# Row halves, a third score bank and moved copies in a 32-head cross-attention stage

**Profile.** One profiled execution on the slowest core, in us unless ns is written; L12 is line 12 of the kernel. 1 busy time (PEld: TensorE's weight loads), 2 busy tenths in 40 slices (PEclk: granted clock), 3 DMA queues, 4 the chain that ended last, 5 costly groups with the idle time before them and its releaser, 6 DMA issues. The chain is left out here.

```text
span 804.8 us, 13314 instructions
## 1 busy us (share of the span) xinstructions
PE 716.4 (89%) x4826; PEld 464.7 (58%) x4826; DVE 577.6 (72%) x1117; ACT 425.7 (53%) x888; POOL 198.6 (25%) x298
## 2 busy tenths in 40 slices
PE   5999989999999999999746569999489999879997
PEld 3555666666676766666422435566344444468886
DVE  5578678686767768677489855575669999665665
ACT  4558754544636454462659555555356666533322
POOL 2423010303113030321317124220121111362450
PEclk9999999999999999999979679999859999969999
DMA  4725432120211112010052016220110323303111
GB/s 121 188 67 159 152 73 69 51 56 25 79 26 56 30 51 75 6 44 14 15 162 49 9 28 176 68 55 2 32 31 22 88 64 88 113 2 107 60 46 53
DMA packets 50272, 52.50 MB, mean 65 GB/s; under 512 B 10116, under 2 KB 40900, under 8 KB 50100
## 3 DMA queue, kind: packets, MB, share of 16 engines
q1 hardware_dynamic: 49574, 51.32, 23.3%
q10 hardware_dynamic: 634, 0.33, 0.2%
HBM read 26.84 MB, written 2.04 MB: 36 GB/s over the span
## 5 line engine op out<-in xcount | busy, mean ns | idle before, releaser
L427 DVE TENSOR_REDUCE a_nm<-ps 128x2 f32<-128x512 f32 (+1 forms) x112 | 75.3, 688 | 28.1 <-PE ps L723 19.4
L2500 DVE TENSOR_REDUCE x_nm<-ps 128x2 f32<-128x512 f32 x128 | 84.9, 686 | 12.4 <-PE ps L2641 10.1
L2585 ACT ACTIVATE x_pt<-ps 128x1024 f32<-128x1024 f32 x64 | 62.5, 1021 | 34.6 <-PE ps L2669 33.9
L1537 PE MATMUL ps<-m_xp,m_mp 128*128 128x512 f32 x288 | 75.4, 398 | 1.0 <-DVE m_wr L1227 1.0
L1408 ACT ACTIVATE m_junk<-ps,m_nm 128x256 bf16<-128x256 f32 x128 | 58.7, 485 | 22.7 <-DVE m_nm L1244 22.7
L1191 POOL TENSOR_SCALAR fw<-fw,finv 128x256 f32<-128x256 f32 x24 | 11.7, 486 | 216.3 <-PE ps L1615 216.3
L2641 PE MATMUL ps<-kx,a_qs 96*128 96x256 bf16 x256 | 53.1, 296 | 8.1 <-DMA a_qs<-a_ks 6.4
L1537 PEld LDWEIGHTS ps<-m_xp,m_mp 128*128 128x128 f32 x288 | 50.8, 188 | 14.7 <-issue 5.3
L3069 PE MATMUL ps<-x_xp,x_wp 128*128 128x512 f32 x216 | 55.2, 406 | 0.0
L1207 DVE TENSOR_TENSOR m_qcs<-ps,mw_tab 64x512 f32<-64x512 f32 x64 | 44.0, 688 | 7.3 <-PE ps L1537 4.2
L1214 DVE TENSOR_TENSOR m_qcs<-ps,mw_tab 128x512 f32<-128x512 f32 x64 | 41.1, 684 | 7.5 <-PE ps L1537 7.2
(11 more groups left out here) (306 smaller groups left out, 1687.3 us busy)
## 6 DMA issues: line engine op xcount, KB each, us to landing
a_qs<-a_parts SPq DMA_DIRECT2D x48, 128.0 KB
a_ks<-a_parts SPq DMA_DIRECT2D x48, 128.0 KB
m_q<-m_qs SPq DMA_DIRECT2D x32, 128.0 KB
x_gb<-scr_g SPq DMA_DIRECT2D x8, 512.0 KB, 3.6
fw<-in_f_w SPq DMA_DIRECT2D x12, 256.0 KB
a_qs<-a_ks SPq DMA_DIRECT2D x48, 64.0 KB
mw_wq<-in_m_wq SPq DMA_DIRECT2D x8, 256.0 KB, 2.9
mw_wo<-in_m_wo SPq DMA_DIRECT2D x8, 256.0 KB, 2.7
```

The source lines that it names most:

```text
L427: dve.tensor_reduce(dst, src, AX.X, ALU.max, negate=True).then_inc(mx_done.sem, 1)
L1537: mm = pe.matmul(c.ps[:, QB_BANKS[k], :], mp[:, p % 2, w, dt, tile * P:(tile + 1) * P], xp[:, x, dt, half_cols(half)], start=((dt, w, x) = ...
L2500: dve.tensor_reduce(nm[:, n % ITEMS, QT * u:QT * u + QT], c.ps[:, u % 2, :].rearrange("p (t k) -> p t k", t=QT), AX.X, ALU.max, negate=Tru ...
L2585: act.activation(pt[:, n % 2, kt, :], c.ps[:, 2 + 2 * kt:4 + 2 * kt, :].rearrange("p b n -> p (b n)"), ACT.Exp, scale=SCALE).then_inc(exp_ ...
```

**Starting point.**

| what | before |
|---|---|
| median of 3 runs | 805.69 us (805.66 to 806.32) |
| the profiled execution, its own time | 806.62 us |
| its span in the trace | 804.8 us |
| TensorE (PE) busy | 716.4 us, 89% |
| VectorE (DVE) busy | 577.6 us, 72% |
| ScalarE (ACT) busy | 425.7 us, 53% |
| mean granted TensorE clock | 0.949 |
| the stage in the trace | from 572.3 to about 705 us |

**Computes.**

```python
def _layernorm(x, axis=-1, eps=1e-05):
    m = jnp.mean(x, axis=axis, keepdims=True)
    v = jnp.var(x, axis=axis, keepdims=True)
    return (x - m) / jnp.sqrt(v + eps)

def _L1_xattn_ref(q, k, v):          # B, S, E = 4, 256, 256; k and v: 4 x 256 x 64
    QH, KVH = (32, 8)
    D = E // QH
    G = QH // KVH
    b, s, _ = q.shape
    qh = q.reshape(b, s, KVH, G, D).transpose(0, 2, 3, 1, 4)
    kh = k.reshape(b, s, KVH, D).transpose(0, 2, 1, 3)
    vh = v.reshape(b, s, KVH, D).transpose(0, 2, 1, 3)
    scale = 1.0 / jnp.sqrt(jnp.float32(D))
    scores = jnp.einsum('bkgsd,bktd->bkgst', qh, kh) * scale
    attn = jax.nn.softmax(scores, axis=-1)
    out = jnp.einsum('bkgst,bktd->bkgsd', attn, vh)
    return out.transpose(0, 3, 1, 2, 4).reshape(b, s, E)

x = x + _L1_xattn_ref(_layernorm(x, axis=-1), ctx_512, ctx_512)
```

**Modification.**

- The stack of keys and queries has 48 rows (50 with the shift rows) instead of 96 (98). Units of queries lie alternately in partitions 0 to 49 and 64 to 113, and the keys are stored in both places. The ring holds six units instead of three. The zero rows are gone.
- In the steady loop, the two 256-column score matmuls of an item enclose one 512-column transposed score matmul of the item four behind it, which lies in the other row half.
- Scores go to three banks in turn (0, 1, 7) from item LAG on, instead of two.
- ScalarE, not VectorE, copies the value products out.
- The maxima of two items are turned by one pair of matmuls, copied out at once (16 rows) and sent by one DMA; LAG is 5 instead of 4, and TLAG 4 instead of 3.
- In the loop both value products stand behind the four units of scores.

```diff
-    GROUPS, S_ROWS, T_ROWS, HD = 8, 96, 98, 8
+    GROUPS, S_ROWS, T_ROWS, HD = 8, 48, 50, 8
+    BASES = (0, 64)
...
-    LAG, TLAG = 4, 3
-    MAXR = 8
+    LAG, TLAG = 5, 4
+    MAXR = 16
...
-        def queries(rows, n, h, count=1):
-            return qx[rows, n // 4 % RINGS, 4 * (n % 4) + h:4 * (n % 4) + h + count, :]
+        def own_rows(n, first, last):
+
+            base = BASES[n // 4 % 2]
+            return slice(base + first, base + last)
+
+        def queries(n, first, last, h, count=1):
+            at = n % 4 * 4 + h
+            return qx[own_rows(n, first, last), n // 8 % RINGS, at:at + count, :]
+
+        def score_bank(n, u):
+
+            i = 4 * n + u
+            return i % 2 if n < LAG else (0, 1, 7)[(i - 4 * LAG) % 3]
+
+        def max_bank(m):
+
+            return c.ps[0:MAXR, 7, 0:SEQ] if 2 * m < TLAG else c.ps[0:MAXR, 6, SEQ:2 * SEQ]
...
                 for n in range(TLAG, N):
-                    max_rows_in(n)
+                    if n % 2 == 0:
+                        max_rows_in(n // 2)
...
-                        if step == 0:
-                            sp.wait_ge(st_done.sem, st_done.at(8 * (k - RINGS + 1)))
+                        if step == 0 and k >= 2 * RINGS:
+                            sp.wait_ge(st_done.sem, st_done.at(8 * (k - 2 * RINGS + 1)))
...
-                def outputs(n):
-                    b, g = place(n)
-                    dve.wait_ge(av_done.sem, av_done.at(n + 1))
-                    if b >= 2 and g == 0:
-                        dve.wait_ge(dense_out.sem, dense_out.at(64 * (b - 1)))
-                    dve.tensor_scalar(av[:, b % 2, g, :], c.ps[:, 6, 0:SEQ], 1.0, None, ALU.mult)\
-                        .then_inc(out_done.sem, 1)
...
+                def outputs(n):
+                    b, g = place(n)
+                    act.wait_ge(av_done.sem, av_done.at(n + 1))
+                    if b >= 2 and g == 0:
+                        act.wait_ge(dense_out.sem, dense_out.at(64 * (b - 1)))
+                    act.activation(av[:, b % 2, g, :], c.ps[:, 6, 0:SEQ], ACT.Copy).then_inc(out_done.sem, 1)
...
                 for n in range(N - 1):
                     exponentials(n + 1, 0)
-                    if n + TLAG < N:
-                        max_rows(n + TLAG)
                     exponentials(n + 1, 1)
+                    if n % 2 and n + TLAG < N:
+                        max_rows((n + TLAG) // 2)
+                    outputs(n)
+                outputs(N - 1)
...
+                def may_score(n, u):
                     if u == 0 and n % 4 == 0:
                         pe.wait_ge(part_in[n // 4].sem, part_in[n // 4].at(16 * TERMS))
-                    if n > 0 or u > 1:
-                        pe.wait_ge(mx_done.sem, mx_done.at(4 * n + u - 1))
+                    i = 4 * n + u
+                    if i == 4 * LAG + 2:
+                        pe.wait_ge(mt_done.sem, mt_done.at(TLAG // 2))
+                    elif i > 4 * LAG + 2:
+                        pe.wait_ge(mx_done.sem, mx_done.at(i - 2))
+                    elif i > 1:
+                        pe.wait_ge(mx_done.sem, mx_done.at(i - 1))
+
+                def score(n, u, qt):
+                    b, g = place(n)
+                    return pe.matmul(c.ps[:, score_bank(n, u), qt * SEQ:(qt + 1) * SEQ],
+                                     queries(n, 0, S_ROWS, u).squeeze(1)[:, qt * P:(qt + 1) * P],
+                                     kx[own_rows(n, 0, S_ROWS), g, seq_cols(b)], start=True, stop=True)
...
+                def side_by_side(n, u, n_t, kt, h):
+
+                    may_score(n, u)
+                    if h == 0:
+                        may_score_t(n_t, kt)
+                    score(n, u, 0)
+                    mm = score_t(n_t, kt, h)
+                    if h:
+                        mm.then_inc(st_done.sem, 1)
+                    score(n, u, 1).then_inc(s_done.sem, 1)
...
                 for n in range(N - LAG):
-                    scores(n + LAG, 0)
-                    scores_t(n + 1, 0)
-                    scores(n + LAG, 1)
+                    side_by_side(n + LAG, 0, n + 1, 0, 0)
+                    side_by_side(n + LAG, 1, n + 1, 0, 2)
+                    side_by_side(n + LAG, 2, n + 1, 1, 0)
+                    side_by_side(n + LAG, 3, n + 1, 1, 2)
                     product(n, 0)
-                    max_transpose(n + TLAG)
-                    scores(n + LAG, 2)
                     product(n, 1)
-                    scores(n + LAG, 3)
-                    scores_t(n + 1, 1)
+                    if n % 2 and n + TLAG < N:
+                        max_transpose((n + TLAG) // 2)
```

More of the change, by code:

```diff
@@ L1870, in _ @@
                         .then_inc(w_in, 16)
-                keys.clear(sp)
+                sp.wait_ge(keys.made.sem, 1)
                 alibi.moves(sp, keys)
@@ L2193, in open @@
         self.turnable = sb("ordered", [P, TT, CTX])
-        self.ones, self.zeros = sb("ones", [P, TOK], BF16), sb("zeros", [P, TOK], BF16)
+        self.ones = sb("ones", [P, TOK], BF16)
         self.full, self.rest, self.parts = sb("full", [CTX, TOK]), sb("rest", [CTX, TOK]), sb("parts", [CTX, 3, TOK], BF16)
@@ L2225, in constants @@
         pool.memset(self.ones[:, :], 1.0).then_inc(self.made.sem, 1)
[L2226 to L2233, removed]
     def remainder(self, pool):
@@ L2245, in send @@
     def send(self, sp):
+        for base in self.BASES:
+            sp.dma_start(self.kx[base + self.S_ROWS:base + self.T_ROWS, :, :],
+                         self.ones[0:2, :].unsqueeze(1).broadcast_to([2, self.GROUPS, TOK])).then_inc(self.sent.sem, 16)
         for part, done in enumerate((self.hi_done, self.mid_done, self.lo_done)):
@@ L2249, in send @@
                 if p == part:
[L2250 to L2253, removed]
+                    for base in self.BASES:
+                        sp.dma_start(self.kx[base + term:base + self.S_ROWS:TERMS, :, :], self.parts[:, part, :])\
+                            .then_inc(self.sent.sem, 16)
+        sp.wait_ge(self.sent.sem, 16 * 2 * (TERMS + 1))
 def cross_attention(c, keys):
@@ L2266, in cross_attention @@
     N = BATCH * GROUPS
-    S_ROWS, T_ROWS = keys.S_ROWS, keys.T_ROWS
+    S_ROWS, T_ROWS, BASES = keys.S_ROWS, keys.T_ROWS, keys.BASES
     UNITS = N // 4
-    LAG, TLAG = 4, 3
-    MAXR = 8
+    LAG, TLAG = 5, 4
+    MAXR = 16
     SCALE = 8.0 ** -0.5
@@ L2292, in cross_attention @@
         one8 = sb("one8", [P, 4 * QT])
-        nm, nms = sb("nm", [P, ITEMS, 4 * QT]), sb("nms", [P, ITEMS, 2, 4 * QT], BF16)
-        mT = sb("mT", [MAXR, ITEMS, SEQ], BF16)
+        nm, nms = sb("nm", [P, ITEMS, 4 * QT]), sb("nms", [P, ITEMS // 2, 2, 2, 4 * QT], BF16)
+        mT = sb("mT", [MAXR, ITEMS // 2, SEQ], BF16)
         rec, on = sb("rec", [P, 2, HEADS]), sb("on", [P, 2, DIM])
@@ L2307, in cross_attention @@
         part_in = [c.counter(f"at_in{k}") for k in range(UNITS)]
-        m_in = [c.counter(f"at_m{i}") for i in range(ITEMS)]
+        m_in = [c.counter(f"at_m{i}") for i in range(ITEMS // 2)]
         s_done, mx_done = c.counter("at_s"), c.counter("at_mx")
@@ L2368, in slot_values, with half_max, shift_rows @@
             return bank[:, :, :, 0:HD], bank[:, :, :, HD:HD + 1].squeeze(3)
-        def shift_rows(n):
-            return queries(slice(S_ROWS, T_ROWS), n, 0, 4)
+        def half_max(n, low):
+            return nms[:, n // 2 % (ITEMS // 2), low, n % 2, :]
+        def shift_rows(m):
+            return queries(2 * m, S_ROWS, T_ROWS, 0, 8)
         with nc.Block() as block:
@@ L2381, in send, with max_rows_in @@
                         if p == part:
[L2382 to L2387, removed]
+                            sp.dma_start(qx[BASES[k % 2] + term:BASES[k % 2] + S_ROWS:TERMS, k // 2 % RINGS, :, :],
+                                         parts[:, dt, part, seq_cols(b)]).then_inc(part_in[k].sem, 16)
+                def max_rows_in(m):
+                    i = m % (ITEMS // 2)
+                    sp.wait_ge(mt_done.sem, mt_done.at(m + 1))
+                    sp.dma_start(shift_rows(m), mT[:, i, :]).then_inc(m_in[i].sem, 16)
                 gate_in = c.counter("x_gate_in")
@@ L2438, in split_maxima @@
                     pool.wait_ge(mx_done.sem, mx_done.at(4 * (n + 1)))
-                    pool.tensor_tensor(nms[:, n % ITEMS, 0, :], nm[:, n % ITEMS, :], one8[:, :], ALU.mult)\
+                    pool.tensor_tensor(half_max(n, 0), nm[:, n % ITEMS, :], one8[:, :], ALU.mult)\
                         .then_inc(nh_done.sem, 1)
                     pool.wait_ge(nh_done.sem, nh_done.at(n + 1))
-                    pool.tensor_tensor(nms[:, n % ITEMS, 1, :], nm[:, n % ITEMS, :], nms[:, n % ITEMS, 0, :],
+                    pool.tensor_tensor(half_max(n, 1), nm[:, n % ITEMS, :], half_max(n, 0),
                                        ALU.subtract).then_inc(nl_done.sem, 1)
@@ L2500, in maxima @@
                         dve.tensor_reduce(nm[:, n % ITEMS, QT * u:QT * u + QT],
```

(110 more changed lines are left out.)

**Estimate beforehand.** VectorE was taken to bound the steady stretch, at 2.74 us without the copy, ScalarE just below. An 8.4 us item gain against about 3 us of fill was taken as 6 us, giving 799.5 us, range 793 to 811.

**After the run.** New time over old: 0.9966, so close to no change.

| kernel | median | ratio to before, 95% interval |
|---|---|---|
| before | 805.67 us (12 runs, 804.93 to 808.08) | 1 |
| after | 803.89 us (12 runs, 801.06 to 805.31) | 0.9966 [0.9954, 0.9979] |

The change makes the kernel faster by 1.8 us, 0.34%. Forecast were 799.5 us and a gain of 6 us, so the direction was right and the size was not.

The account below looks back on a forecast made before the run.

Parts of the forecast that it names:

- VectorE sets the pace: four maxima of 686 ns and a copy of 415 ns, 3.16 us.: Steady stretch before the change: VectorE limits each item at 3.16 us; without the copy it needs 2.74 us.
- 2.85 us per item, a gain of 0.31 us on 27 items, 8.4 us.: Steady stretch after the change: near-equal engine loads plus about 0.1 us of handshakes give 2.85 us per item, gaining 8.4 us.
- ScalarE, for which the forecast had 2.58 us: Steady item: two exponentials, the moved copy and half a copy of maxima take ScalarE 2.58 us, just below VectorE.
- The row halves may run at the same time, 1.76 us falling towards 0.9.: TensorE's score pairs: 1.76 us per item, falling towards 0.9 us if the row halves really overlap.
- The longer lag costs about 3 us of fill.: Fill of the stage: the lag grows by one item, costing about 3 us more, partly at the low clock.
- 6 us as the sum.: Whole change: 8.4 us gained on steady items against about 3 us of fill, taken as 6 us in sum.
- the tail that it names: End of the stage: the added tail item costs about a steady item, little lost; outputs queue behind exponentials there.
- The feared case, a clock that never rises.: Thin matmuls neither overlap nor raise the clock: TensorE limits at 4 us or more, 815 us; slower had 0.24.

**Why the gain was a third of the forecast.**

**The cause of the measured outcome.** The change does make an undisturbed item faster, by 0.54 us, but it left the order of SyncE's queue as it was, and that order now stops TensorE. With only the query transfers issued two items earlier, the changed kernel took 798.75 us instead of 803.89 us. With the writes of finished products moved out of their way as well (the mended kernel in what follows), it took 794.4 us, 11.6 us below the kernel before as measured beside it (805.98 us). So about 9.5 us of the available gain were lost there.

**Why the transfers are late.** In the kernel before, the transfers of a unit's last part stood in the queue behind the maxima of item 4k-4, which ScalarE copies out in the middle of step 4k-7 of the loop, and the unit's first scores came in step 4k-4: about 2.5 items, 8 us. In the kernel after, they stand behind a pair of items whose maxima are turned only at the end of step 4k-7, and the larger lag asks for the scores in step 4k-5: one item, 2.6 us. From issue to the first scores one such transfer took 3.9 us (630.80 to 634.72 us), and SyncE spends about 0.65 us on each issue. The list of waits of the kernel after, from 600 to 690 us (total us, times, longest):

```profile
PE ps L2661 <- DMA a_qs<-a_ks: 10.2, 5, 3.7
```

The five waits are not alike. At three units, with no write of finished products near, the wait was 1.0 to 1.2 us, and from issue to first scores it took 2.4 to 2.6 us, as here:

```profile
618.23 0.62 SPq L2396 DMA_DIRECT2D a_qs<-a_ks  x1
...
620.63 0.28 PE L2661 MATMUL ps<-kx,a_qs 48*128 48x256 bf16 x1 [1.03 <-DMA a_qs<-a_ks]
```

At the two units with writes in the queue the wait was 3.7 and 3.2 us: two writes stood before the transfer and two behind it, and from issue to first scores it took 3.9 and 3.7 us. So besides the late place in the queue, a landing that was 1.2 to 1.5 us slower beside the writes has its part in the two long stops. No run separates the two.

The ring of six units that the change brings had room for earlier transfers; it was not used. The Trainium skill, page "DMA: Bandwidth & Descriptors", section "Rules for kernel authors", advises to issue a transfer early and to wait late; by that rule the trace agrees, since with the issue alone moved these waits were gone from the list and the time fell by 5.1 us.

**The low clock behind the long stops.** The stretches of the kernel after behind a stop of 1.03 us, before, in and behind its longest stop, and behind the one of 3.2 us:

```profile
620.60:626.00 5.40, 4.62 (x61) 2.39 (x63) 4.82 (x8) 4.66 (x7) 0.41 (x2) 1.00 0.14 50
622.00:630.60 8.60, 7.49 (x103) 3.79 (x104) 8.24 (x14) 8.29 (x13) 1.21 (x6) 1.00 0.19 46
630.60:634.70 4.10, 0.40 (x8) 0.00 (x0) 0.75 (x2) 0.85 (x2) 0.40 (x2) 0.73 0.54 99
634.70:642.00 7.30, 6.98 (x66) 3.28 (x67) 5.08 (x9) 4.89 (x7) 0.47 (x3) 0.68 0.13 31
...
662.40:669.50 7.10, 6.68 (x58) 2.94 (x58) 4.97 (x8) 4.68 (x6) 0.44 (x3) 0.56 0.22 60
```

TensorE stood idle for 3.7 us, the clock fell to 1.2 GHz, and much of the next 7.3 us ran at it; the next item took 4.0 us by VectorE's starts (635.38 to 639.38 us) instead of 2.6. Not every stop did this: behind the two of 1.0 us the clock was 1.00, and behind the one of 1.2 us it was 0.78 in the next 3.2 us. How the 9.5 us divide between the stops and the clock behind them was not measured. The thin matmuls alone are not to blame: in the mended kernel they ran at 1.00 from 615 us on. And the kernel before, with 96-row matmuls and its query transfers made late, took 826.87 us and had 0.50 for 6.6 us behind a stop of 3.33 us. Whether thin matmuls lose the clock more easily behind a shorter stop stays open: this kernel kept 1.00 behind a stop of 2.19 us, while the changed kernel with only the query transfers issued earlier had 0.73 in the 6.3 us behind a stop as long (638.70 to 645.00 us). The Trainium skill, page "TensorE: Matmul & The Clock Gate", section "What's actually happening", says that the slow clock is the default state and that activity releases it; the rows above agree.

Now the forecast, step by step.

- **"VectorE sets the pace: four maxima of 686 ns and a copy of 415 ns, 3.16 us."** The sum met the measured item of 3.16 us by accident. The records overlap: with scores at hand, 16 maxima take 10.2 us, 0.64 us each from start to start, and the copy adds 0.33 us. VectorE's own need was thus about 2.7 us: with the copy back on VectorE and scores at hand, four maxima and a copy took 2.72 us from start to start. What held the kernel before at 3.16 us was, as far as the runs show, the hand-over of two score banks. VectorE's timeline of the kernel before shows a gap in each item, and three maxima in 2.04 us where four without waits take 2.48:

```profile
615.69 0.69 DVE L2500 TENSOR_REDUCE x_nm<-ps 128x2 f32<-128x512 f32 x1 [0.20 <-PE ps L2641]
616.29 0.41 DVE L2509 TENSOR_SCALAR x_av<-ps 128x256 f32<-128x256 f32 x1
616.63 2.04 DVE L2500 TENSOR_REDUCE x_nm<-ps 128x2 f32<-128x512 f32 x3
618.88 0.69 DVE L2500 TENSOR_REDUCE x_nm<-ps 128x2 f32<-128x512 f32 x1 [0.20 <-PE ps L2641]
```

  With the queue mended but two banks instead of three, the changed kernel took 805.98 us and 3.15 us an item, no better than before, though its VectorE had no copy to make. With three banks and the copy back on VectorE it took 800.02 us, of which an added wait for the shared bank is a part. A third bank in the kernel before itself was not tried.

- **"2.85 us per item, a gain of 0.31 us on 27 items, 8.4 us."** Too small. Undisturbed, the products of items start 2.62 us apart (608.05 to 615.92 us is three items in the kernel after), a gain of 0.54 us, 14.6 us over 27 items. ScalarE, for which the forecast had 2.58 us, is as full as VectorE there (9.48 and 9.44 of 10 us).

```profile
608.05 1.07 PE L2724 MATMUL ps<-x_pt,a_ks 128*32 128x256 f32 x16
...
615.92 1.07 PE L2724 MATMUL ps<-x_pt,a_ks 128*32 128x256 f32 x16
```

- **"The row halves may run at the same time, 1.76 us falling towards 0.9."** They do. One 512-column transposed score in one half and two 256-column scores in the other repeat every 0.21 to 0.23 us in the timeline of the kernel after; in the kernel before, where they run one after the other, the same work took about 0.44 us. The Trainium skill, page "TensorE: Matmul & The Clock Gate", section "Part 3: Packing small matmuls — row/col tiling", says that small matmuls in different tiles of the array, addressed by row group and column group, run concurrently; these rows agree. What the overlap alone is worth in time was not tried; with two banks it gained nothing (805.98 us). The kernel before left it little to hide: between 615.26 and 618.44 us, one item, only three of TensorE's starts came about 0.1 us later than the same instructions take elsewhere in the item. By this estimate TensorE alone needed about 2.9 us there, so an item of 2.62 us may well need the overlap too.

```profile
606.55 0.39 PE L2691 MATMUL ps<-a_qs,kx 50*128 50x512 bf16 x1
606.67 0.38 PE L2661 MATMUL ps<-kx,a_qs 48*128 48x256 bf16 x2
606.78 0.38 PE L2691 MATMUL ps<-a_qs,kx 50*128 50x512 bf16 x1
606.88 0.27 PE L2661 MATMUL ps<-kx,a_qs 48*128 48x256 bf16 x1
606.99 0.38 PE L2691 MATMUL ps<-a_qs,kx 50*128 50x512 bf16 x1
```

- **"The longer lag costs about 3 us of fill."** About right. From the first scores to the first value product it was 17.6 us before (581.80 to 599.42) and 21.1 us after (580.78 to 601.83), 3.4 us more. With 14.6 us gained this leaves 11.2 us, near the 11.6 us that the mended kernel shows.

- **"6 us as the sum."** The two terms, 8.4 and 3 us, leave 5.4 us; the forecast gives no reason for the rest, and the tail that it names would have taken from the gain.

- **The step that failed.** The forecast took the steady stretch as undisturbed and never asked when a unit's transfers are issued relative to their first use. It so put the wait for them at nothing, and these waits and what follows them cost about 9.5 us. The item gain that was set too low, 8.4 us instead of 14.6, hid a part of this: 14.6 less 3.4 less 9.5 us is 1.7 us, against 1.8 us measured. With the forecast's own item gain and fill, the 9.5 us would have made the kernel about 4 us slower; that the direction came out right is luck.

- **The feared case, a clock that never rises.** It did not come; the clock was 0.50 from 595 to 605 us (0.61 in the kernel before) and 0.99 in the next 10 us. The clock did matter, but behind the long stops.

**What to carry to other kernels.**

When a change batches a hand-over or shifts a lag, recount for every transfer of the loop how many items lie between its issue and its first use, in the order of the issuing queue: here that slack fell from 2.5 items to one, and the stops that followed ate most of the gain. A sum of mean instruction durations that meets the measured period is no proof that this engine sets the pace; look for the small gaps and for the start-to-start distance when inputs are at hand. After one late transfer is mended, read the trace again, since the same queue may hold the next one.

**What the runs showed of the hardware.**

- Two matmul streams in partitions 0 to 49 and 64 to 113 overlap nearly fully: 0.22 us instead of 0.44 us for the same columns.
- Reductions over 128x512 from PSUM have records of 684 ns, but start 0.60 us apart within a group of four (2.48 us for four) and 0.64 us apart in a long row (10.2 us for 16).
- An idle time of 3.7 us on TensorE was followed by 7.3 us at a mean granted clock of 0.68, in which the next item took 4.0 us instead of 2.6. Behind idle times of 1.0 us it was 1.00; behind two of 2.19 us it was 1.00 with 96-row matmuls and 0.73 with 48-row ones, in two kernels.
- The last query transfer of a unit took 2.4 to 2.6 us from issue to first use, and 3.7 to 3.9 us with writes of 72 KB around it.
